# A fused recurrent-mix, gated-attention and expert kernel: per-turn order of the variance, squares, scores, values and second norm

### What does this kernel compute?

```python
# block 1: eight steps of a linear layer along the tokens, from both sides
a = x @ W1 + b1
for _ in range(8):
    up   = relu(a + shift_r(up)   @ W2.T + b2)
    down = relu(a + shift_l(down) @ W2.T + b2)
h = relu(x @ W3 + b3 + shift_r(up) @ W4.T + b4 + shift_l(down) @ W4.T + b4)

# block 2: a gated recurrence over tokens, on the layer-normed h
xn = (h - mean(h)) / sqrt(var(h) + 1e-5)
q, k, v, gates i, f, o = linear maps of xn
# scan over tokens of (M, n, m) with exponential gates; out = sigmoid(o) * (M q) / |n.q|
h = h + out / sqrt(mean(out**2) + 1e-8) * norm_scale

# block 3: eight experts of three layers on the second layer norm of h, mixed by a softmax
h = h + experts((h - mean(h)) / sqrt(var(h) + 1e-5))
```

### What does the change do?

Five edits, all of them in full turns only, but for the choice of the swapped banks:

- PE, layer 1: the two variance products (`same_half` into QB 2 and 3) stand one each ahead of the sums of banks 2 and 3 instead of behind the layer, and bank 2 is swapped there, so that both banks' sums use the two tiles that the variance leaves free.
- ACT: the squares of the attention output (`squares`) stand behind those of the first norm: half 0 behind the eviction of bank 0 in layer 1, half 1 between the two evictions of layer 2. The evictions of layers 1 and 2 are each split in two.
- PE: the last two score products (6, 7) stand between layer 6 and layer 7 instead of behind layer 7.
- DVE: the first half of the weighted values V stands behind the products with the queries (`qe_out`) instead of behind scores 6 and 7. `second_norm` is a name for code that stays where it was.
- ACT: `second_factor` (the exponentials of the second norm) stands between the evictions of layer 7 instead of behind the values' transposes.

```diff
--- before.py
+++ after.py
@@ -282,7 +282,7 @@
         ahead = {n: sem("ahead_" + n) for n in ("l1_mm", "h1", "l2_mm", "h2")}
 
         SWAPPED = {(k, late): (1, 3) for k in range(1, 8) for late in (False, True)}
-        SWAPPED[3, True] = (1, 2, 3)
+        SWAPPED[1, True] = SWAPPED[3, True] = (1, 2, 3)
         turned = {(j, k, late): sum(j in SWAPPED[i, late] for i in range(1, k)) % 2
                   for j in range(4) for k in range(1, 9) for late in (False, True)}
 
@@ -559,7 +559,7 @@
 
             def relu(it, k, js=range(4)):
 
-                for j in js if k in ON_ACT else (0, 2):
+                for j in js if k in ON_ACT else [j for j in js if j % 2 == 0]:
                     act.wait_ge(s["mix_mm"], 32 * it + 4 * k + j + 1)
                     nc.scalar.activation(U3[:, 2 * j:2 * j + 2, 1:T + 1], rowsof(TB[j][:, :]), ACT.Relu)\
                         .then_inc(s["relu_a"], 1)
@@ -646,7 +646,7 @@
                     act.wait_ge(s["hr_out"], 2 * l + h + 1)
                     nc.scalar.activation(SQL[:, hs(h)], HR[:, hs(h)], ACT.Square).then_inc(s["sqo_out"], 1)
 
-                if late:
+                if late and not full:
                     squares(0)
                     if not last:
                         squares(1)
@@ -661,12 +661,17 @@
                     squares(1)
                 if last_late:
                     ahead_h2(5)
-                if mix:
+                if full:
+                    relu(it, 1, (0,))
+                    squares(0)
+                elif mix:
                     relu(it, 1)
                 if att:
                     if not plain:
                         after(act, s["oe_out"], 2 * a)
                     for h in range(2):
+                        if full and h == 1:
+                            relu(it, 1, (2,))
                         act.wait_ge(s["var_mm"], 2 * a + h + 1)
                         nc.scalar.activation(RS_FS[:, hs(h)], QB[2 + h][:, :], ACT.Ln, bias=TOK_EPS)\
                             .then_inc(s["rs_ln"], 1)
@@ -676,7 +681,11 @@
                             .then_inc(s["rs_out"], 1)
                 if last:
                     ahead_h1(1)
-                if mix:
+                if full:
+                    relu(it, 2, (0,))
+                    squares(1)
+                    relu(it, 2, (2,))
+                elif mix:
                     relu(it, 2)
                 if att and plain:
                     att_plain(a, ga)
@@ -764,7 +773,11 @@
                     ahead_h1(4)
                     ahead_h2(3)
                     ahead_h1(5)
-                if mix:
+                if full:
+                    relu(it, 7, (0, 1))
+                    second_factor()
+                    relu(it, 7, (2, 3))
+                elif mix:
                     relu(it, 7)
                 if it == 1:
                     row_deviations()
@@ -772,8 +785,6 @@
                     for h in range(2):
                         act.wait_ge(s["ut_mm"], 2 * a + h + 1)
                         nc.scalar.activation(LF_UT[:, hs(h)], QB[h][:, :], ACT.Identity).then_inc(s["ut_out"], 1)
-                    if full:
-                        second_factor()
                     act.wait_ge(s["ut0_mm"], a + 1)
                     nc.scalar.activation(UT0[:, :], QB[2][:, :], ACT.Identity).then_inc(s["ut0_out"], 1)
                 if att:
@@ -883,7 +894,13 @@
             def layer(it, k, buf, late, beside=None):
 
                 for p in range(2):
-                    if p == 1 and late and k == 3:
+                    if p == 1 and beside and k == 1:
+                        for h, j in enumerate((2, 3)):
+                            beside(h)
+                            bank_sum(it, k, j, late)
+                            inputs(k, j, buf, late)
+                        continue
+                    if p == 1 and beside:
                         for h, j in enumerate((3, 2)):
                             beside(h)
                             bank_sum(it, k, j, late)
@@ -1095,14 +1112,17 @@
                     pe.wait_ge(s["den_sq"], 2 * G - 1)
                     pe.transpose(QB[0][0:1, 0:P], wide_f[:, 0:1], ident[:, :]).then_inc(range_mm, 1)
                     ahead_step(6)
-                if mix:
-                    layer(it, 1, buf, late)
-                if att:
-                    for h in range(2):
-                        pe.wait_ge(s["sq_out"], 2 * a + h + 1)
-                        if not plain:
-                            after(pe, s["hr_out"], 2 * a + h - 1)
-                        same_half(QB[2 + h], mean_mat, SQ[:, hs(h)], s["var_mm"])
+                def variance(h):
+                    pe.wait_ge(s["sq_out"], 2 * a + h + 1)
+                    if not plain:
+                        after(pe, s["hr_out"], 2 * a + h - 1)
+                    same_half(QB[2 + h], mean_mat, SQ[:, hs(h)], s["var_mm"])
+
+                if mix:
+                    layer(it, 1, buf, late, variance if full else None)
+                if att and not full:
+                    for h in range(2):
+                        variance(h)
                 if last:
                     pe.wait_ge(s["den_sq"], 2 * G - 2)
                     ahead_step(1)
@@ -1120,7 +1140,7 @@
                     same_half(QB[2 + h], mean_mat, SQL[:, hs(h)], s["rms_mm"])
 
                 if mix:
-                    layer(it, 3, buf, late, rms)
+                    layer(it, 3, buf, late, rms if late else None)
                 if late and (plain or not mix):
                     for h in range(2):
                         rms(h)
@@ -1166,6 +1186,7 @@
                         mm.then_inc(s["var2_mm"], 1)
                 if full:
                     second_pair(it, 6, buf, late)
+                    scores(a, (6, 7))
                     first_pair(it, 7, buf, late)
                     project(a, l, 5, late)
                     second_pair(it, 7, buf, late)
@@ -1218,8 +1239,6 @@
                             pe.wait_ge(rec, J * REC + 2)
                             pe.matmul(QB[0][:, :], sel, K[:, hs(h)], start=True, stop=True)
                             pe.matmul(QB[1][:, :], sel, Q[:, hs(h)], start=True, stop=True).then_inc(bcast_mm, 1)
-                if full:
-                    scores(a, (6, 7))
                 if mix:
                     final(it, buf, late, *((turn_values, denominator) if att and not plain else ()))
                 if att and not plain:
@@ -1613,6 +1632,16 @@
                             .then_inc(s["q_out"], 1)
                 if mix:
                     relu(it, 4)
+                def weighted_value(h):
+                    dve.wait_ge(s["proj_mm"], 12 * a + 10 + h + 1)
+                    nc.vector.scalar_tensor_tensor(out=V[:, hs(h)], in0=QB[2 + h][:, :], scalar=col("bv"), in1=SQ[:, hs(h)],
+                                                   op0=ALU.add, op1=ALU.mult).then_inc(s["u_out"], 1)
+
+                def second_norm():
+                    for h in range(2):
+                        dve.wait_ge(s["rs2_out"], 2 * l + h + 1)
+                        nc.vector.tensor_tensor(xn2(gl, h), hh(gl, h), RSL[:, hs(h)], ALU.mult).then_inc(s["xn2_out"], 1)
+
                 def running_max(ns):
                     dve.wait_ge(s["decay0_out"], a + 1)
                     after(dve, s["nq_out"], 2 * a)
@@ -1664,6 +1693,8 @@
                         dve.wait_ge(s["e2_out"], 2 * a + h + 1)
                         dve.wait_ge(s["q_out"], 2 * a + h + 1)
                         nc.vector.tensor_tensor(MR[:, hs(h)], RS_FS[:, hs(h)], Q[:, hs(h)], ALU.mult).then_inc(s["qe_out"], 1)
+                    if full:
+                        weighted_value(0)
                     dve.wait_ge(s["carry_out"], a + 1)
                     dve.wait_ge(s["ik_out"], 2 * a + 2)
                     nc.vector.scalar_tensor_tensor(out=IK4[:, :, 1, 0:1], in0=carry[:, :].unsqueeze(2), scalar=math.exp(-REF),
@@ -1676,10 +1707,9 @@
                     relu(it, 6)
                 if att and not plain:
                     scores(a, range(6, 8))
-                    for h in range(2):
-                        dve.wait_ge(s["proj_mm"], 12 * a + 10 + h + 1)
-                        nc.vector.scalar_tensor_tensor(out=V[:, hs(h)], in0=QB[2 + h][:, :], scalar=col("bv"), in1=SQ[:, hs(h)],
-                                                       op0=ALU.add, op1=ALU.mult).then_inc(s["u_out"], 1)
+                    if not full:
+                        weighted_value(0)
+                    weighted_value(1)
                     for n in range(SB):
                         dve.wait_ge(s["u_out"], 2 * a + n // 2 + 1)
                         nc.vector.tensor_scalar(V0[:, C * n:C * n + C], V[:, T * n:T * n + C], lam[:, n:n + 1],
@@ -1689,9 +1719,7 @@
                 if mix:
                     relu(it, 7)
                 if late and gl < G - 1:
-                    for h in range(2):
-                        dve.wait_ge(s["rs2_out"], 2 * l + h + 1)
```

(2 more changed lines are left out.)

### Where does the old version spend its time?

How to read it: one execution, slowest core, us unless ns; L and a number is a source line. 1 busy time by engine, 2 the same in 40 slices (tenths; PEclk the granted TensorE clock), 3 DMA queues, 4 the chain that set the end, 5 groups by cost and what they waited for, 6 DMA issues and landing times.

```text
span 542.1 us, 11823 instructions
## 1 busy us (share of the span) xinstructions
PE 513.6 (95%) x4698; PEld 242.6 (45%) x4698; DVE 420.2 (78%) x711; ACT 370.6 (68%) x663; POOL 143.1 (26%) x156
## 2 busy tenths in 40 slices
PE   5999999999999999999999998989899999999994
PEld 4534455544554554554554543344333333333331
DVE  6438989958968968978978968994478888866674
ACT  1668779769869869869869869865545555455550
POOL 9400111140150150150160161240123132332120
PEclk9999999999999999999999999998999999999998
DMA  3440000000000000000000000000002122121212
GB/s 71 92 101 2 1 23 1 2 23 2 1 23 2 1 23 2 1 24 2 1 2 1 1 2 1 1 2 1 1 2 40 26 34 39 22 40 21 40 21 44
DMA packets 41145, 10.03 MB, mean 19 GB/s; under 512 B 39669, under 2 KB 39837, under 8 KB 41085
## 3 DMA queue, kind: packets, MB, share of 16 engines
q1 hardware_dynamic: 39941, 8.32, 8.5%
q0 software_dynamic: 768, 0.69, 0.6%
q10 hardware_dynamic: 376, 0.21, 0.2%
HBM read 4.62 MB, written 4.59 MB: 17 GB/s over the span
## 4 chain that ended last, share of the span: by engine, by line
PE 58%; DVE 31%; issue 5%; ACT 4%; DMA 1%; ACTq 0%; DVEq 0%
PE QB L1297 10%; PE TB L1041 9%; PE TB L880 8%; PE TB L1049 5%; DVE AT L1440 5%; PE QB L1049 4%; DVE M L1622 3%; PE QB L958 3%; DVE U L1409 3%; PE QB L931 2%; PE TB L958 2%; PE TB L862 2%; PE QB L951 2%; ACT LF_UT L687 2%; DVE V L1681 2%
## 5 line engine op out<-in xcount | busy, mean ns | idle before, releaser
L880 PE MATMUL TB<-U,w2T 64*64 64x512 f32 x896 | 148.4, 599 | 0.5 <-ACT U L564 0.5
L564 ACT ACTIVATE U<-TB 128x512 f32<-128x512 f32 x176 | 96.2, 601 | 33.9 <-PE TB L862 33.5
L804 ACT ACTIVATE E<-TB,bn_t 128x512 f32<-128x512 f32 x106 | 67.1, 684 | 63.3 <-PE TB L1041 63.3
L862 PE MATMUL TB<-X,w_in 42*64 42x512 bf16 x512 | 75.8, 382 | 4.5 <-DMA X<-x_parts_by_row 3.0
L1041 PE MATMUL TB<-XN,fw 64*64 64x512 f32 x512 | 70.7, 599 | 1.5 <-ACT E L572 1.5
L880 PEld LDWEIGHTS TB<-U,w2T 64*64 64x64 f32 x896 | 52.0, 134 | 39.1 <-issue 14.2
L1409 DVE TENSOR_SCALAR U<-TB 128x512 f32<-128x512 f32 x80 | 52.4, 684 | 15.1 <-PE TB L862 15.1
L931 PE MATMUL QB<-XC_IS,wproj 64*64 64x512 f32 x384 | 60.3, 598 | 1.5 <-ACT LI L696 1.0
L1297 PE MATMUL QB<-E,fwo 64*64 64x512 f32 x216 | 56.0, 590 | 0.8 <-DVE E L1753 0.8
L1297 PE MATMUL QB<-E,fwo_sw 64*64 64x512 f32 x216 | 55.2, 590 | 0.0
L497 POOL TENSOR_TENSOR IK<-NN,M 128x512 f32<-128x512 f32 x16 | 20.1, 1275 | 120.2 <-DVE NN L1673 120.2
(11 more groups left out here) (260 smaller groups left out, 960.4 us busy)
## 6 DMA issues: line engine op xcount, KB each, us to landing
result<-V SPq DMA_DIRECT2D x64, 64.0 KB, 1.8
X<-x_parts_by_row SPq DMA_DIRECT2D x45, 48.0 KB
XN<-in_ffn_v SPq DMA_DIRECT2D x2, 256.0 KB, 4.8
XN<-in_ffn_g SPq DMA_DIRECT2D x2, 256.0 KB, 8.2
x_parts_by_row<-XN SPq DMA_DIRECT2D x3, 112.0 KB, 2.8
fw<-in_ffn_W POOLq DMA_DIRECT2D x2, 128.0 KB, 3.8
XN<-in_x SPq DMA_DIRECT2D x1, 224.0 KB, 2.8
X<-x_parts_by_row ACTq DMA_DIRECT2D x3, 48.0 KB
```

The lines of the kernel that those rows point to most:

```text
L564: nc.scalar.activation(U3[:, 2 * j:2 * j + 2, 1:T + 1], rowsof(TB[j][:, :]), ACT.Relu)\
L804: nc.scalar.activation(H1[(N_AHEAD + i) % 2][:, k, :], TB[k][:, :], ACT.Relu, bias=bn_t[:, 0, p:p + 1]).then_inc(b["h1"], 1)
L862: mm = pe.matmul(TB[j][half[out_half], :], w_in[D * r:D * r + KA, 0, :], XB[D * r:D * r + KA, buf, 512 * j:512 * j + 512], start=(k == 0), ...
L880: pe.matmul(TB[j][half[r ^ (j in SWAPPED[k, late])], :], w2T[half[r], D * r:D * r + D], U3[half[r], 2 * j:2 * j + 2, 2 * down:2 * down + T ...
```

### How long did it take before?

| what | value |
|---|---|
| median of three runs | 548.57 us (545.21 to 549.11) |
| profiled execution, its own time | 543.99 us |
| its span | 542.1 us |
| mean granted TensorE clock | 0.99 |
| PE busy | 513.6 us, 95% |
| DVE busy | 420.2 us, 78% |
| ACT busy | 370.6 us, 68% |
| GpSimd (POOL) busy | 143.1 us, 26% |
| chain that ended last | PE 58%, DVE 31%, issue 5%, ACT 4% |

### What was expected?

Each of six turns was taken as bound by a chain of waits through PE, ACT to the gate, DVE, then PE. 0.35 - 0.2 + 0.1 = 0.25 us, times six 1.5 us, took 548.57 to 547.0 us, range 542.5 to 550.0.

### What happened to the run time?

Run time went up by 0.57%.

| | before | after |
|---|---|---|
| median of 20 runs | 545.98 us | 548.36 us |
| ratio, 95% interval | | 1.0057, 1.0033 to 1.008 |
| span of the profiled execution | 542.1 us | 546.3 us |
| mean granted TensorE clock | 0.99 | 0.987 |
| turn 2, from the first eviction of the final sums to the next | 41.13 us | 43.26 us |

By the ratio the kernel became slower by 0.57%, about 3.1 us (1.8 to 4.4); the two medians differ by 2.4 us, which lies inside that. The six full turns grew by 3.45 us, so the loss lies in them; the rest of the two spans' difference, 0.8 us, is there before turn 1 ends.

The account below looks back on a forecast made before the run.

Parts of the forecast that it names:

- The forget gate's first exponential on ScalarE (ACT): Front of each full turn: variance on free PE tiles and moved squares bring the gate 0.35 us sooner, at most 0.54.
- The cap: ACT before the gate: all 14 operations stay ahead, idle only 0.20 and 0.34 us, so at most 0.54 us sooner.
- DVE's work in that stretch is neither removed nor shortened: DVE from the forget gate to the scaled values' end: work unchanged, so a turn shrinks only if the gate comes sooner.
- A new DVE wait of 0.2 us, less 0.1 us hidden by the moved work: Turn's end: value projection ends at 269.20 us, DVE wants it at 269.02; about 0.2 us lost, 0.1 us perhaps hidden.
- The earlier second norm, worth nothing: Behind the scaled values: a DVE wait of 1.16 us goes, but PE holds the chain there, so no gain.
- The slower side, by a late layer 7: Turn's end: late layer 7 delays final sums and value transposes, net 0.7 us per turn, 553 us; slower by over 1%: 0.05.
- Six equal turns: Whole kernel: six full turns of 40.7 us, each taken to gain the same 0.25 us.
- The sum: Per turn 0.35 - 0.2 + 0.1 = 0.25 us, times six 1.5 us, from 548.57 to 547.0 us.
- The 3.2 us named for a gate gain of 0.54 us: Upper end of the total gain over six turns: up to 3.2 us if the gate gains all 0.54.

### Why was the prediction wrong?

The prediction was 1.5 us faster; the change made the kernel slower by 0.57%, about 3.1 us. The main cause is at the end of each full turn. The first half of the weighted values was moved ahead of the second scan on VectorE (DVE). That makes the scan, and GpSimd's product that starts behind it, 1.04 us later behind the query products, and so pushes the product into DVE's four scaled values (V0). The first V0 then stands until the product is over: 1.17 us for an operation that takes 0.28 us when nothing is beside it. A full turn gains 0.76 us in front and loses 1.02 us there; only turn 2 loses in front too, 1.08 us. The early values cost 0.86 us a turn in the changed kernel. With them alone put back the turn fell from 40.98 to 40.12 us and the kernel took 0.9962 of the time before (0.9942 to 0.9981). With GpSimd's product cut to a column instead, and DVE's order left as changed, the turn fell to the same 40.12 us, and the kernel took 0.9952 (0.9928 to 0.9975).

- **The forget gate's first exponential on ScalarE (ACT), called the gate here, predicted 0.35 us sooner, at most 0.54.** This term was mis-sized: it came 0.76 us sooner. The cap was the sum of the idle times printed before two ACT operations. Such a time is counted from the printed end of the operation before, but an operation printed with 0.6 us frees ACT for the next after 0.5 us: the first norm's two logarithms started 0.80 us apart before, and with the new order every operation up to the gate starts 0.5 to 0.6 us behind the last. With the variance and the squares moved alone, the turn took 39.96 instead of 40.70 us, so 0.74 us arrived at its end, and the kernel took 0.992 of the time (0.988 to 0.996).
- **Behind the gate, "DVE's work in that stretch is neither removed nor shortened".** That is the step that failed. The instructions are the same, but one of them became longer, and nothing in the sum stood for that: from the query products to the end of the scaled values DVE took 6.92 us instead of 5.90, of which 0.65 us are the scaled values, 1.76 instead of 1.11. The prediction followed waits of DVE and TensorE (PE) and never asked what the later scan releases on the third engine, and where that lands. The kernel before already held a hint: there the product ran 0.44 us into the first V0, which took 0.52 us.
- **A new DVE wait of 0.2 us, less 0.1 us hidden by the moved work.** There is a wait, printed as 0.29 us, and the scan comes 0.37 us later for it, not 0.1. Nothing was hidden: with the values moved alone the scaled values started 4.78 us behind the query products, as before. In the changed kernel these 0.37 us make GpSimd's product later still. With that product cut, the wait was still there and the turn was held by PE; with the values moved alone, and no such wait, the turn still grew by 0.67 us.
- **The earlier second norm, worth nothing.** Its DVE products now start without waiting and take 1.28 instead of 2.51 us, and no turn became shorter by it.
- **The slower side, by a late layer 7, 0.7 us a turn net, 553 us.** The sign was right and the mechanism wrong: the last two score products ahead of layer 7 and the second norm's exponentials between its evictions together cost 0.16 us a turn (40.12 us with both, 39.96 without).
- **Six equal turns.** Turn 2 is not equal: there DVE folds expert weights between an eviction of layer 1 and the gate. The gate came 1.08 us later instead of 0.76 sooner. That turn alone lost 2.13 us of the 3.45. What in the first half of the change makes that eviction late is not settled by a run. Making the variance behind the layer in that turn changed nothing, and the sums of banks 2 and 3 still ended 0.85 us later than before; that leaves the swap of bank 2.
- **The sum.** The 3.2 us named for a gate gain of 0.54 us leaves the wait out; with its 0.1 us net it is 6 x 0.44 = 2.6 us. That the 547.0 us forecast stands only 1.4 us from the 548.36 measured is luck: it was reckoned from a median of three, 548.57 us, where twenty runs gave 545.98.

The Trainium skill, page "SBUF — State Buffer", section "SBUF: two separate sides", says that VectorE and GpSimd share a pair of SBUF ports under an exclusive lock: the one that starts first has the pair for its whole instruction, and the other is blocked rather than given a part of the bandwidth. The trace agrees: one V0 of four is long, and it ends within 0.1 us of GpSimd's product.

The same page, in section "Who interferes with whom", says that the order of issue decides who blocks. The trace agrees: GpSimd's second product started at 275.61 us and the first V0 at 275.80, and GpSimd's two products kept their 1.25 us each while V0 stood still.

### What carries over to other kernels?

An operation moved ahead on a full engine makes everything behind it later, and one of those may be what releases GpSimd: look up where GpSimd's work will land, and keep VectorE's operations of the kind that it holds up out of that stretch, at least on the critical path. Cap a gain by the starts of operations, not by the printed idle times, and price the first of a row of "equal" turns apart. A change of several moves is best split before it is judged: one half of this one, alone, took 0.992 of the time (0.988 to 0.996, and 2.7 us off the traced turns), and the other took more than that away.

### What did the runs show of the hardware?

- A VectorE operation that GpSimd holds up shows as busy, not as idle: the first scaled value (V0, from SBUF to SBUF) takes 1.17 instead of 0.28 us, and no wait is printed. With GpSimd's product cut to a column all four took 0.86 us together.
- Not every VectorE operation is held up: the weighted values themselves, read from PSUM and SBUF, took 0.74 to 0.75 us beside GpSimd's product and away from it.
- GpSimd pays too where it comes second: its gating products, two of 1.28 us each, took 3.39 us beside the second norm's products in the changed kernel, which had started at 277.48.

```profile
277.73 3.39 POOL L503 TENSOR_TENSOR EO<-EO,RS_FS 128x512 f32<-128x512 f32 x2 [0.84 <-DVE V_UT L1715]
```
